# A graph network kernel: an order of its own for the first four steps, with constants and weights loaded through ScalarE's queue

### Which function is being tuned?

```python
def _L0(H, A, mask, W, b):            # symmetric normalised graph convolution
    A_hat = A + eye
    dis = (A_hat.sum(-1) + 1e-8) ** -0.5
    out = (dis[:, :, None] * A_hat * dis[:, None, :]) @ (H @ W.T + b)
    return relu(out * mask[:, :, None])
def _L1(x, adj, gamma, beta, W_self, W_neigh):
    xn = layernorm(x) * gamma + beta
    L = eye - rsqrt(adj.sum(1))[:, :, None] * adj * rsqrt(adj.sum(2))[:, None, :]
    return softplus(xn @ W_self + (L @ xn) @ W_neigh)
def _L2(x, adj, weight, bias):
    d = adj.sum(1) ** -0.5
    return (d[:, :, None] * adj * d[:, None, :]) @ (x @ weight) + bias
def _L3(x, mask, ...):
    h = relu(bn(conv1d(x.T, conv1_w)))            # kernel size 1
    h = bn(conv1d(h, conv2_w, pad=8))             # 17 taps
    x_conv = relu(h + x.T).T
    s = x @ w_se.T + b_se                         # 3 columns
    A = exp(-squared_distances(s)) * mask
    x_nmp = A @ relu(x @ w_msg.T + b_msg)
    gi, gh = concat([x_conv, x_nmp]) @ w_ih.T + b_ih, x @ w_hh.T + b_hh
    r, z = sigmoid(gi_r + gh_r), sigmoid(gi_z + gh_z)
    return (1 - z) * tanh(gi_n + r * gh_n) + z * x
```

### Which lines change?

Every engine gets a written order for the work of the first four steps, in which work of a batch may stand anywhere; from then on the steady loop runs with its order as it was. The 18 loads of constants and weights are issued by ScalarE, in four places between its activations; SyncE keeps the loads of the batches, and issues the adjacency matrices and the features of batch 2 as its third and fourth loads. The split of the weights is cut into six high and six low pieces, each with a place of its own. The raw weights share their memory with the gate tiles, and the first gate activation waits for the last low piece. In the diff the orders are written several calls to a line, and cut after conv2 of batch 1 begins. `do_h0p`, `do_w0`, `do_a0` are the three products of the first layer, `do_z1p`, `do_w1n`, `do_w1`, `do_a1` those of the second, `do_a2`, `do_w2` of the third, `do_htp` the transpose ahead of the last.

```diff
-        w_raw = sb("w_raw", [P, NW, P])
+        w_ms = sb("w_ms", [P, 2, P])
...
+        with nc.sbuf_tensor("w_raw", [P, N_SPLIT, P], f32) as w_raw:
+            pass
         ge = sb("ge", [P, 2, GP])
         rz = sb("rz", [P, 2, GP])
...
         @block.sync
...
+            do_lda(1)
+            do_ldx(1)
+            do_lda(2)
+            do_ldx(2)
+            do_ldb(1)
+            do_lda(3)
+            do_ldb(2)
+            do_lda(4)
+            do_ldb(3)
+            do_ldx(3)
+            do_lda(5)
+            do_ldb(4)
+            do_ldb(5)
+            do_ldx(4)
+            do_ldb(6)
+            do_ldx(5)
+            do_lda(6)
+            do_lda(7)
+            do_ldx(6)
+            do_ldx(7)
+            do_st(1)
+            do_st(2)
+            do_ldb(7)
+            for k in range(4, 28):
+                do_ldx(k + 4)
+                do_lda(k + 4)
+                do_ldb(k + 4)
+                do_st(k - 1)
...
         @block.scalar
...
+            def do_whi0():
+                act.wait_ge(S["loads_weights"], 2 * 16)
+                nc.scalar.activation(w_hi[:, W_CONV1:W_CONV1 + 1], w_raw[:, W_CONV1:W_CONV1 + 1], ACT.Copy).then_inc(S["weights_hi"], 1)
+            def do_whi1():
+                act.wait_ge(S["loads_weights"], 2 * 16)
+                nc.scalar.activation(w_hi[:, W_CONV2:W_CONV2 + TAPS:2], w_raw[:, W_CONV2:W_CONV2 + TAPS:2], ACT.Copy).then_inc(S["weights_hi"], 1)
+            def do_whi2():
+                act.wait_ge(S["loads_gates"], 2 * 16)
+                nc.scalar.activation(w_hi[:, W_HH:W_HH + 3], w_raw[:, W_HH:W_HH + 3], ACT.Copy).then_inc(S["weights_hi"], 1)
+            def do_whi3():
+                act.wait_ge(S["loads_weights"], 2 * 16)
+                nc.scalar.activation(w_hi[:, W_CONV2 + 1:W_CONV2 + TAPS:2], w_raw[:, W_CONV2 + 1:W_CONV2 + TAPS:2], ACT.Copy).then_inc(S["weights_hi"], 1)
+            def do_whi4():
+                act.wait_ge(S["w_sum_made"], 1)
+                nc.scalar.activation(w_hi[:, W_SUM:W_SUM + O_TAPS], w_raw[:, W_SUM:W_SUM + O_TAPS], ACT.Copy).then_inc(S["weights_hi"], 1)
+            def do_whi5():
+                act.wait_ge(S["loads_gates"], 2 * 16)
+                nc.scalar.activation(w_hi[:, W_IH:W_IH + 6], w_raw[:, W_IH:W_IH + 6], ACT.Copy).then_inc(S["weights_hi"], 1)
...
+            def do_ldfirst():
                 for dst, src in ((w0[:], w0_t), (mask_sb[:], mask_t), (b0_bc[:], rows[0:1, :].broadcast_to([P, P]))):
-                    sp.dma_start(dst, src).then_inc(S["loads_first"], 16)
+                    nc.scalar.dma_start(dst, src).then_inc(S["loads_first"], 16)
...
+            def do_ldconsts():
+                act.wait_ge(S["fills_set"], 1)
...
+                    nc.scalar.dma_start(dst, src).then_inc(S["loads_consts"], 16)
...
+            def do_ldconv():
+                nc.scalar.dma_start(w_raw[:, W_CONV1, :], conv1_t).then_inc(S["loads_weights"], 16)
+                nc.scalar.dma_start(w_raw[:, W_CONV2:W_CONV2 + TAPS, :], conv2_t).then_inc(S["loads_weights"], 16)
...
+            def do_ldgates():
+                nc.scalar.dma_start(w_raw[:, W_HH:W_HH + 3, :], hh_t).then_inc(S["loads_gates"], 16)
+                nc.scalar.dma_start(w_raw[:, W_IH:W_IH + 6, :], ih_t).then_inc(S["loads_gates"], 16)
...
+            def do_ldmsg():
+                act.wait_ge(S["fills_set"], 2)
+                nc.scalar.dma_start(w_ms[:, 0, :], msg_t).then_inc(S["loads_msg"], 16)
...
+            def do_gez(n):
+                if n == 1:
+                    act.wait_ge(S["weights_lo"], 6)
...
+            do_ldfirst(); do_bb(1); do_xh0(1); do_h0t(1); do_ldconv(); do_bb(2); do_u0(1); do_ldconsts()
+            do_xh0(2); do_z1a(1); do_z1t(1); do_whi0(); do_whi1(); do_self1(1); do_ldgates(); do_h0t(2)
+            do_spa(1); do_spe(1); do_spl(1); do_ldmsg(); do_whi2(); do_u0(2); do_whi3(); do_whi4()
+            do_h2(1); do_z2t(1); do_xh0(3); do_z1a(2); do_bb(3); do_z1t(2); do_xh3(1); do_self1(2)
+            do_ht(1); do_hthi(1); do_h0t(3); do_spa(2); do_spe(2); do_spl(2); do_c1(1); do_c1hi(1)
+            do_hir(1); do_hil(1); do_whi5()
...
         @block.vector
...
+            def do_wlo0():
+                dve.wait_ge(S["weights_hi"], 1)
+                nc.vector.tensor_tensor(w_lo[:, W_CONV1:W_CONV1 + 1], w_raw[:, W_CONV1:W_CONV1 + 1], w_hi[:, W_CONV1:W_CONV1 + 1].bitcast(f32),
+                                        ALU.subtract).then_inc(S["weights_lo"], 1)
...
+            def do_wlo1():
+                dve.wait_ge(S["weights_hi"], 2)
+                nc.vector.tensor_tensor(w_lo[:, W_CONV2:W_CONV2 + TAPS:2], w_raw[:, W_CONV2:W_CONV2 + TAPS:2], w_hi[:, W_CONV2:W_CONV2 + TAPS:2].bitcast(f32),
+                                        ALU.subtract).then_inc(S["weights_lo"], 1)
...
+            do_deg(1); do_deg0(1); do_pina(1); do_pinb(1); do_st0(1); do_mv0(1); do_is0(1); do_deg(2)
+            do_pin0(1); dve.wait_ge(S["rsd_done"], 1); do_sin(1); do_dm(1); do_pina(2); do_r0d(1); do_deg0(2); do_nm0(1)
+            do_st0(2); do_pinb(2); do_is0(2); do_adjt(1); do_deg(3); do_cin0(1); do_y0(1); do_mv0(2)
+            do_pin0(2); do_adjt(2); do_t0(1); do_cs0(1); do_x1(1); do_r0d(2); do_st1(1); do_cin(1)
+            do_mv1(1); do_nm0(2); do_cc(1); do_stc(1); do_e1(1); do_mvc(1); do_pin1(1); do_nmq(1)
+            do_adjt(3); do_wsum(); do_consts(); do_sin(2); do_deg0(3); do_cin0(2); do_ns(1); do_pina(3)
+            do_st0(3); do_y1(1); do_mv0(3); do_wlo0(); do_pin0(3); do_dm(2); do_cs0(2); do_pre(1)
+            do_wlo1(); do_pinb(3); do_y0(2); do_sp(1); do_x2(1); do_t0(2); do_st2(1); do_mv2(1)
+            do_pin2(1); do_x1(2); do_st1(2); do_r2d(1); do_nm2(1); do_r0d(3); do_mv1(2); do_is0(3)
+            do_cc(2); do_stc(2); do_nm0(3); do_mvc(2); do_e1(2); dve.wait_ge(S["e1_done"], 2); do_pin1(2); do_st0(4)
+            do_cin(2); do_mv0(4); do_nmq(2); do_x3(1); do_pin0(4); do_st3(1); do_mv3(1); do_pin3(1)
+            do_deg(4); do_nm3(1); do_adjt(4); do_pina(4); do_y1(2); do_ns(2); do_cin0(3); do_bnc()
+            do_wlo2(); do_pre(2); do_dm(3); do_sin(3); do_htlo(1); do_mp(1); do_deg0(4); do_cs0(3)
+            do_pinb(4); do_y0(3); do_ssq(1); do_sp(2); do_sq(1); do_x2(2); do_cin(3); do_c1lo(1)
+            do_st2(2); do_t0(3); do_mv2(2); do_wlo3(); do_pin2(2); do_x1(3); do_lol(1); do_st1(3)
+            do_lor(1); do_r2d(2); do_mv1(3); do_nm2(2); do_is0(4); do_cs(1); do_cc(3); do_e1(3)
+            do_stc(3); dve.wait_ge(S["cs_hi_done"], 1)
...
         @block.tensor
...
+            def tap_p(n, t):
+                if t == 0:
+                    pe.wait_ge(S["c1_lo_done"], n)
+                    if n == 1:
+                        pe.wait_ge(S["weights_lo"], 2)
...
+            do_h0p(1); do_w0(1); do_a0(1); do_z1p(1); do_w1n(1); do_w1(1); do_a1(1); do_h0p(2)
+            do_w0(2); do_a0(2); do_a2(1); do_w2(1); do_z1p(2); do_w1n(2); do_w1(2); pe.wait_ge(S["y1_done"], 2)
+            do_htp(1); do_a1(2); pe.wait_ge(S["ht_hi_done"], 1); pe.wait_ge(S["ht_done"], 1); do_h0p(3); do_msg(1); do_w0(3); do_conv1(1)
+            do_a0(3); taps(tap_p, 1, 0, 9); do_hhz(1); do_trl(1); do_trr(1); taps(tap_q, 1, 0, 6); do_a2(2); do_dist(1)
+            taps(tap_q, 1, 6, 8); do_w2(2); taps(tap_r, 1, 0, 3); do_a3(1); do_z1p(3); taps(tap_r, 1, 3, 7); do_w1n(3)
...
```

More of the change, by code:

```diff
@@ L280, in graph_net, with wait @@
         x_stored = (S["x_stored_0"], S["x_stored_1"])
-        def wait(eng, sem, n):
+        def wait(eng, sem, n, each=1):
             if n > 0:
[L286 to L294, removed]
+                eng.wait_ge(sem, each * min(n, NG))
         block = ctx.enter_context(nc.Block())
@@ L341, in body @@
[L341 to L354, removed]
@@ new lines, in _ @@
+            do_rsd(3)
+            do_x2b(1)
+            do_rs0(3)
+            do_rs2(1)
+            do_bnpow()
+            do_q1(2)
+            do_crs(2)
+            do_rs3(1)
+            do_rs0(4)
+            do_rsd(4)
+            do_x2b(2)
+            do_rs2(2)
+            do_crs(3)
+            do_q1(3)
+            do_he(1)
+            do_rs3(2)
+            do_ho(1)
+            do_x2b(3)
+            do_rs2(3)
+            do_q1(4)
+            do_rs0(5)
+            do_rsd(5)
@@ new lines, in _ @@
+            do_rs3(3)
+            do_crs(4)
+            do_he(2)
+            do_ho(2)
+            do_rsd(6)
+            do_rs2(4)
+            do_rs0(6)
+            do_x2b(4)
+            do_he(3)
+            do_ho(3)
+            do_q1(5)
+            do_rs3(4)
+            do_crs(5)
+            do_rsd(7)
+            do_rs0(7)
+            do_x2b(5)
+            do_rs2(5)
+            do_q1(6)
+            do_crs(6)
+            do_he(4)
+            do_ho(4)
+            do_rs3(5)
+            for k in range(4, 28):
+                do_rsd(k + 4)
+                do_rs0(k + 4)
+                do_x2b(k + 2)
+                do_rs2(k + 2)
+                do_q1(k + 3)
+                do_crs(k + 3)
+                do_ho(k + 1)
```

(448 more changed lines are left out.)

2017 lines of the change are left out of this document (1433 added, 584 removed).

### What does the profiler show before the change?

The page is one execution under the profiler, slowest core; times in us unless marked ns, Lnnn a source line. Parts: engine busy times, 40 slices in busy tenths (PEclk is TensorE's granted clock), DMA queues, the critical chain, the costliest instruction groups (busy, mean ns, idle before and its releaser), DMA issues.

```text
span 939.8 us, 19550 instructions
## 1 busy us (share of the span) xinstructions
PE 880.6 (94%) x6368; PEld 825.1 (88%) x6368; DVE 848.5 (90%) x3282; ACT 801.4 (85%) x1794; POOL 351.3 (37%) x302
## 2 busy tenths in 40 slices
PE   2349999999999999999999999999999999999995
PEld 1348999999999999999999999999999999999984
DVE  4588999999999999999999999999999999999754
ACT  3547999999999999999998999999999999998863
POOL 3233443443434334334443444434434334342210
PEclk9959999999999999999999999999999999999997
DMA  6111111011112110211111011111110111200000
GB/s 168 34 34 35 35 47 46 16 43 45 36 46 47 46 42 17 46 35 46 46 46 46 30 29 46 35 46 46 46 47 14 44 44 37 47 12 13 12 12 23
DMA packets 120966, 37.19 MB, mean 40 GB/s; under 512 B 70048, under 2 KB 120608, under 8 KB 120736
## 3 DMA queue, kind: packets, MB, share of 16 engines
q1 hardware_dynamic: 120864, 35.94, 16.2%
HBM read 27.54 MB, written 8.39 MB: 38 GB/s over the span
## 4 chain that ended last, share of the span: by engine, by line
PE 90%; DVE 4%; ACT 3%; SPq 1%; issue 1%; DMA 1%; POOL 0%; DVEq 0%; ACTq 0%
PE bank_conv L862 12%; PE bank_conv L863 11%; PE bank_conv L864 11%; PE bank_c L855 9%; PE bank_a L855 6%; PE bank_a L849 5%; PE bank_hn L855 3%; PE bank_rb L964 3%; PE bank_in L855 3%; PE bank_rb L855 3%; PE bank_z L862 2%; PE bank_rb L863 2%; PE bank_z L864 2%; PE bank_rb L864 2%; PE bank_rb L862 2%; PE bank_z L863 2%
## 5 line engine op out<-in xcount | busy, mean ns | idle before, releaser
L862 PE MATMUL bank_conv<-c_hi,w_hi 128*128 128x264 f32 (+1 forms) x544 | 161.1, 296 | 1.2 <-DVE c_lo L661 1.2
L863 PE MATMUL bank_conv<-c_lo,w_hi 128*128 128x264 f32 (+1 forms) x544 | 156.1, 287 | 0.0
L864 PE MATMUL bank_conv<-c_hi,w_lo 128*128 128x264 f32 (+1 forms) x544 | 155.8, 286 | 0.0
L862 PEld LDWEIGHTS bank_conv<-c_hi,w_hi 128*128 128x128 f32 x544 | 102.6, 189 | 4.3 <-DVE c_lo L661 1.6
L863 PEld LDWEIGHTS bank_conv<-c_lo,w_hi 128*128 128x128 f32 x544 | 102.4, 188 | 4.2
L385 POOL TENSOR_TENSOR rsd<-pind,neg_half 128x8 f32<-128x8 f32 x32 | 52.4, 1636 | 140.1 <-DVE pind L834 140.1
L864 PEld LDWEIGHTS bank_conv<-c_hi,w_lo 128*128 128x128 f32 x544 | 102.6, 189 | 0.0
L862 PE MATMUL bank_conv<-cs_hi,w_hi 128*128 128x256 f32 x288 | 84.8, 295 | 0.0
L602 DVE BATCH_NORM_STATS2 st<-x 128x6 f32<-128x128 f32 x384 | 83.5, 281 | 1.2
L863 PE MATMUL bank_conv<-cs_lo,w_hi 128*128 128x256 f32 x288 | 82.4, 286 | 0.0
L864 PE MATMUL bank_conv<-cs_hi,w_lo 128*128 128x256 f32 x288 | 82.3, 286 | 0.0
(11 more groups left out here) (209 smaller groups left out, 3078.7 us busy)
## 6 DMA issues: line engine op xcount, KB each, us to landing
x_in<-in_x SPq DMA_DIRECT2D x32, 256.0 KB, 2.9
adj_in<-in_adj SPq DMA_DIRECT2D x32, 256.0 KB, 3.5
adj_b<-in_adj SPq DMA_DIRECT2D x128, 64.0 KB, 3.3
out<-x SPq DMA_DIRECT2D x32, 256.0 KB, 2.3
w_raw<-in_conv_t SPq DMA_DIRECT2D x1, 1088.0 KB, 5.5
w_raw<-in_ih_t SPq DMA_DIRECT2D x1, 384.0 KB, 5.2
w_raw<-in_hh_t SPq DMA_DIRECT2D x1, 192.0 KB, 4.9
b_bc<-in_rows SPq DMA_DIRECT2D x2, 64.0 KB, 3.4
```

Of the source, the lines that this page charges most:

```text
L862: nc.tensor.matmul(dst, w_hi[:, w], hi, start=start, stop=False)
L863: nc.tensor.matmul(dst, w_hi[:, w], lo, start=False, stop=False)
L864: return nc.tensor.matmul(dst, w_lo[:, w], hi, start=False, stop=stop)
```

### What were the times without the change?

| what | value |
|---|---|
| median of 3 runs | 942.65 us |
| profiled execution, its own time | 943.33 us |
| its span | 939.8 us, mean granted clock 0.982 |
| busy: PE, DVE, ACT, POOL | 880.6, 848.5, 801.4, 351.3 us |
| PE busy from 80 to 90 us | 9.60 us |
| PE busy from 80 to 100 us | 19.60 us |
| PE busy from 90 to 890 us | 799.79 us |
| PE busy from 890 to 940 us | 37.01 us |
| first matmul of conv1 of batch 1 | 70.38 us |

### What did the forecast say?

TensorE sets the pace from about 80 us; before that, batch 1's chain to conv1 does. 942.65 less 10.9 of waits, less 1 for the clock, plus 1 of cost gives 931.75; predicted 931.7 us, range 925.5 to 938.

### Did it help?

Run time went down by 1.1%.

The kernel takes 932.71 us (932.67 to 932.82 in 4 runs) against 942.72 us before (942.31 to 943.05): a ratio of 0.9894, with a 95% interval of 0.9877 to 0.9911. The forecast was 931.7 us, with a range of 925.5 to 938. The two profiled executions differ by 8.9 us in span and the medians by 10.0 us, so about 1 us of the gain cannot be looked up in the traces.

A forecast was written before the change was run, and what follows sets the result against it.

The forecast's parts named there:

- The stretch: Before 80 us, batch 1's chain to conv1 bounds; the whole gain falls there, as the steady loop keeps its order.
- The copy of the high parts: Second layer of batch 1: the 3.9 us weight copy w_hi keeps softplus, ready at 40.1, until 43.73; 3.6 us gained.
- The two low parts: Batch 1: the first w_lo copy holds x3 until 58.47, 0.8 us; the second holds nm3 until 64.19, 1.9 us.
- The start: First layer, batch 1: xh0 waits through bb for late-loaded b0, 1.2 us; y0 stands behind batch 2's degree sum, 2.2 us.
- From xh3 to conv1: Last layer of batch 1: xh3 and ht_lo wait behind products of other batches until 70.35; 1.2 us gained.
- The clock: Granted clock is 0.51 from 50 to 70 us; fewer idle stretches may give back 1 to 2 us, counted as 1.
- The cost of the pieces and the late batches: First steps: split pieces still cost VectorE time and batches 2 to 4 may arrive late; 1 us against the gain.
- The total: Whole kernel: 10.9 us of waits and 1 us of clock gained, 1 us of cost lost, giving 931.75 us.
- The strongest case against the forecast: Steps 1 to 4: ScalarE issues delay activations, pieces interrupt batches 2 to 4, TensorE idles; ends at 946 us; slower 0.03.

### Why was the prediction right?

The main cause of the 10.0 us is that the first batch of graphs reaches its last layer sooner, above all because the split of the weights no longer stands ahead of it. TensorE is full from 80 us on and does 880.6 us of work in both kernels; in the first 80 us it does 43.22 us of it instead of 34.15, and the span is 8.9 us shorter. With the split put back as one high copy and two low ones (and the gate weights loaded earlier for it), all else as changed, the kernel took 939.74 us instead of 932.71: 6.5 us by the ratios, 7.0 by the medians, about two thirds of the gain. The interval of its ratio, 0.9947 to 0.9978, does not touch that of the full change, 0.9877 to 0.9911. Alone in the old order, with well placed pieces, the cut split gave 0.9949, or 4.8 us, so its share depends on what stands around it.

**The stretch.** The forecast looked for the gain only before 80 us, with a steady loop that keeps its pace. It was so: TensorE is busy 799.27 us of the 800 from 80 us, and the final x4 is 8.98 us ahead, as conv1 of the first batch was (9.24 us).

**The copy of the high parts, 3.6 us.** Softplus, which waited for the copy, came 7.58 us earlier than before, and pre just before it 3.99: 3.59 us gained between them. With the copy put back into the changed kernel softplus fell back by 3.60 us more than pre. This term was exact.

**The two low parts, 0.8 and 1.9 us.** From before to after, x3 gained 0.76 us over softplus, and xh3 another 1.83 us. With both put back into the changed kernel x3 lost 0.20 us over softplus and xh3 another 1.83. So the second is confirmed, and of the first only 0.2 us is the copy's in the new order.

**The start, 1.2 and 2.2 us.** xh0 gained 0.84 us instead of 1.2, since nm came at 9.37 instead of 9.01: the adjacency is now loaded and summed ahead of the features. y0 gained 2.12 more, as forecast. With the loads alone moved the kernel took 939.87 us against 942.14, a ratio of 0.9974, and y0 gained the same 2.1 us.

**A gain that the forecast lacked, 1.0 us.** pre, the sum of the second layer's products, came another 1.0 us sooner than y0's lead. Nearly all of it lies in one TensorE product of eight matmuls just ahead of pre: 1.92 us before, 1.06 after. With the split put back it took 1.85 us, though it started at 33.94 us against 33.90 and all ahead of it stood as in the changed kernel; the other kernels of this case had 1.06 to 1.73. What sets it is not shown, so this microsecond is luck, and some 0.8 us of the 6.5 above hang on it.

**From xh3 to conv1, 1.2 us.** This step was wrong, in sign. The lead fell from 10.17 us at xh3 to 9.24 us at conv1, and to 8.27 us at the first tap of conv2. Of the wait that the forecast named, between ht_lo's end and conv1, half did go (0.54 us instead of 1.2). But the way from xh3 to ht_lo became 1.60 us longer: the transpose now stood behind a product of the second batch, and ht_lo behind pre of the second batch and two small operations. c_lo, the low part of conv1's output, whose waits the forecast did not look at, took 1.67 us instead of 0.69.

**The clock, 1 us.** Not seen where it was looked for. The long stretch at the 1.2 GHz level did shrink, from about 46 to 70 us before to about 41 to 58 us after, but TensorE had 10.90 us of work in the first and 10.19 us in the second, and its whole busy time stayed at 880.6 us. The Trainium skill, page "TensorE: Matmul & The Clock Gate", section "Part 1: The HAM clock gate (the "warmup" mystery)", says that the throttled state is the default and activity releases it; the trace agrees, with a granted clock of 1.00 again once TensorE was filled (from 58 us after, from 70 us before). A shorter stretch at the low level with nearly the same work in it gave nothing back here.

**The cost of the pieces and the late batches, 1 us.** The forecast had no ground for a number so small. With the same pieces put into the kernel before, some of them in busy places, the first batch's conv1 activation came 5.4 us sooner (66.00 instead of 71.44 us), and the time was 941.65 against 942.14 us, 0.999 of before: TensorE waited 1.4, 0.4 and 1.7 us behind late pieces and ran 3 us at a granted clock of 0.51. With four of the pieces moved into idle stretches, nothing else changed, it took 937.03 against 941.48 us, 0.9949 of before. So four late pieces of about 1 us each cost 3.9 us in the wrong places, as much as the large copy.

**The total.** It came out near partly because errors cancelled. The waits were forecast at 10.9 us and the lead at conv1 was 9.24; the clock and the cost of the pieces, 1 us each, stood against each other; and the microsecond that was not forecast made up for part of what xh0 and the way to conv1 fell short. The medians are 10.0 us apart and the profiled spans 8.9; the traces do not explain the difference.

**What the rest of the order brings.** Well placed pieces (not in the same places as in the changed kernel) and the moved loads in the old order gave 937.17 us, 0.9943 (0.9922 to 0.9963); the full change gives 0.9894. The 0.49% between them, 4.6 us, is uncertain by 2 us or more. In the traces the first batch's conv1 activation comes at 62.20 us in the changed kernel and at 66.18 us there, 4.0 us apart, but not all of that is order. xh0 starts at 9.56 against 11.68 us; with the loads alone moved it was at 10.40, so 1.3 of these 2.1 us are a late landing of the first loads in that profile, and 0.8 us come from VectorE summing the degrees before it takes the features' statistics. Another 0.7 us is the product ahead of pre (1.06 against 1.73 us). That leaves 2.0 us for the order, 0.8 of them at xh0. It was not taken apart further, and whether the cut split and the moved loads (0.9949 and 0.9974 alone) add up to 0.9923 or to the 0.9943 measured stays open.

The strongest case against the forecast was that load issues on ScalarE delay its activations and that short pieces interrupt the next batches. The first half did not show: 18 issues moved and the run with the loads alone was faster. The second half is real, and took back nearly all of one experiment's gain.

### What carries over to other kernels?

Where one engine is full in the steady state, the opening is worth the time by which that engine becomes full sooner, and a one-off preparation (splitting weights, constants) belongs in idle stretches of its engine, cut into pieces by who needs them first. Follow a gain past the point where it is made: compare the same step of the second and third batch, since a lead of 5.4 us at batch 1 was lost within one step when pieces of about 1 us stood ahead of what the full engine needed next. Load first what the in-order engine meets first, and look at what else shares the place in its queue.

### What did the runs show of the hardware?

**VectorE and GpSimd.** c_lo, a subtraction of 512 columns on VectorE, takes 0.69 us in the kernel before and 1.67 us after, where it begins just behind x2b of GpSimd:

```profile
63.60 1.27 POOL L379 TENSOR_TENSOR x2b<-x,b_bc 128x512 f32<-128x512 f32 x1 [0.38 <-DVE x L1142]
63.75 1.67 DVE L1172 TENSOR_TENSOR c_lo<-c,c_hi 128x512 fp32r<-128x512 f32 x1 [0.16 <-ACT c_hi L556]
```

x2b ends at 64.87 us, and c_lo ends at 65.42, 0.55 us after it: as if it had done most of its work only when GpSimd was done. It happens the other way round too:

```profile
73.47 1.22 DVE L1390 TENSOR_TENSOR w_lo<-w_raw,w_hi 128x1024 fp32r<-128x1024 f32 x1
73.64 1.92 POOL L405 TENSOR_TENSOR q<-pin,neg_half 128x4 f32<-128x4 f32 x1 [2.27 <-DVE pin L1252]
```

GpSimd's power takes 1.92 us instead of about 1.01, begun 0.17 us after a low piece of VectorE and ended 0.87 us after that piece's end (75.56 against 74.69), and the normalisation of the third batch waits for it. The Trainium skill, page "SBUF — State Buffer", section "Who interferes with whom", says that the port pair which GpSimd and VectorE share is an exclusive lock, taken by a VectorE operation with two SBUF inputs against a GpSimd operation that reads SBUF. Both pairs agree with it: each operation that began second took about its usual time plus the rest of the first one's (0.69 + 1.12 = 1.81 us by that, 1.67 measured; 1.01 + 1.05 = 2.06, 1.92 measured).

The other kernels of this case bear it out. c_lo took 1.68 us again where x2b began 0.13 us ahead of it (the changed kernel with the split put back), and never more than 0.70 us in the six kernels in the old order. The power took 1.92 us in both kernels in the old order that had a late low piece just ahead of it, and about 1.01 us every time in the two where that piece was moved away. What these overlaps cost in total was not measured; TensorE waited 2.1 us for c_lo in the changed kernel and 1.2 us before.

**The pace of TensorE and the granted clock.** The same form of product, eight matmuls of 128x128 with the weights of the first layer, took 2.05 us at 13.22 us and 1.08 us at 60.31 us in the kernel after. The rows give a granted clock of 1.00 for both stretches. So early in these traces the granted clock shown does not tell TensorE's pace, and the duration of a known product does. The product ahead of pre in the first batch, 1.92 us before and 1.06 us after, is another such pair, again with 1.00 shown for both.

**The first loads.** With the loads issued alike, the first use of the features came at 5.39, 5.41 and 6.67 us in three profiles of the old order, and the scaled input of the first batch started at 10.40, 10.41 and 11.68 us: the spread of 1.3 us passes on in full.
